# A Mamba stage on one core: the outputs of the tile two slots back go in front of the z projection

### Which function is being tuned?

```python
zxbcdt = _rms(x, norm_w) @ in_proj_w            # z | x, B, C | dt
xBC = silu(conv_b + sum(padded[:, k:k+L, :] * conv_w[:, k] for k in range(4)))
dt = softplus(dt + dt_bias); decay = exp(dt * A)
def step(h, inp):                                # per token, 16 heads of 64, state of 128
    dec, u, bt, ct = inp
    h = h * dec[:, :, None, None] + u[..., None] * bt[:, None, None, :]
    return h, einsum('bhpn,bn->bhp', h, ct)
y = ys + D_skip * xh
u = _rms(y * silu(z), gnorm_w)
return resid + u @ out_proj_w
```

### Which lines change?

The outputs of the tile two slots back are issued ahead of the z projection of the slot's own tile, where they came behind it. No instruction is added or taken away, no wait is changed, and the other engines' programs stay as they were.

```diff
                         for b, m in tile_of(t - 4):
                             project_out(b, m, q)
+                    for b, m in tile_of(t - 2):
+                        outputs(b, m)
                     for b, m in tile_of(t):
                         project_z(b, m)
-                    for b, m in tile_of(t - 2):
-                        outputs(b, m)
                     for b in batch_at(t, 3, 1):
                         total_squares(b)
```

### Where does the old version spend its time?

The page is one execution under the profiler, slowest core; times in us unless marked ns, Lnnn a source line. Parts: engine busy times, 40 slices in busy tenths (PEclk is TensorE's granted clock), DMA queues, the critical chain, the costliest instruction groups (busy, mean ns, idle before and its releaser), DMA issues. The chain is left out here.

```text
span 3134.0 us, 48863 instructions
## 1 busy us (share of the span) xinstructions
PE 2979.7 (95%) x17936; PEld 2234.1 (71%) x17936; DVE 2239.1 (71%) x3549; ACT 1505.4 (48%) x3252; POOL 1716.2 (55%) x1597
## 2 busy tenths in 40 slices
PE   8799999994999999999999999999999689999998
PEld 7645555553777887788778877887787567777775
DVE  3288989985877777777777777777777666666543
ACT  2357767765343333333333343334333377666663
POOL 0148899984766676676667666766676311111110
PEclk9999999997999999999999999999999799999999
DMA  5322333332322332223222322232222543444423
GB/s 192 113 70 93 104 107 105 107 110 93 117 88 72 92 117 77 82 91 114 77 86 91 106 86 85 92 106 77 91 94 92 170 133 126 143 148 151 162 69 100
DMA packets 198941, 331.48 MB, mean 106 GB/s; under 512 B 50592, under 2 KB 87072, under 8 KB 198192
## 3 DMA queue, kind: packets, MB, share of 16 engines
q1 hardware_dynamic: 198272, 327.58, 32.6%
q10 hardware_dynamic: 432, 0.79, 0.1%
HBM read 249.98 MB, written 78.32 MB: 105 GB/s over the span
## 5 line engine op out<-in xcount | busy, mean ns | idle before, releaser
L94 PE MATMUL mb_ps<-mb_yh,mb_wih 128*128 128x512 f32 (+1 forms) x1216 | 494.8, 407 | 16.8 <-DVE mb_cv L1159 7.5
L95 PE MATMUL mb_ps<-mb_yl,mb_wih 128*128 128x512 f32 (+1 forms) x1216 | 483.0, 397 | 0.0
L96 PE MATMUL mb_ps<-mb_yh,mb_wil 128*128 128x512 f32 (+1 forms) x1216 | 482.0, 396 | 0.0
L1317 POOL TENSOR_TENSOR mb_xw<-mb_xp,shared 128x192 f32<-128x192 f32 x256 | 214.6, 855 | 352.4 <-DVE shared L1197 251.7
L1159 DVE SCALAR_TENSOR_TENSOR mb_cv<-mb_ps,shared,mb_cv 128x511 f32<-128x511 f32 (+2 forms) x480 | 355.8, 741 | 57.0 <-ACT mb_cv L1029 44.9
L1724 POOL TENSOR_TENSOR l_sc<-l_sc,l_rs 128x616 f32<-128x616 f32 x64 | 77.9, 1217 | 515.6 <-DVE l_rs L1702 515.6
L1324 POOL TENSOR_TENSOR shared<-shared,mb_g 128x512 f32<-128x512 f32 x256 | 324.7, 1289 | 0.0
L1197 DVE TENSOR_TENSOR_SCAN shared<-shared,first_eyes 128x512 f32<-128x512 f32 x256 | 317.0, 1274 | 0.2 <-DMA shared<-scratch_decay 0.2
L1330 POOL TENSOR_TENSOR shared<-mb_ct,shared 128x384 f32<-128x384 f32 x256 | 296.3, 1177 | 0.0
L94 PEld LDWEIGHTS mb_ps<-mb_yh,mb_wih 128*128 128x128 f32 (+1 forms) x1216 | 224.0, 184 | 85.9 <-DVE mb_cv L1159 14.5
L1309 POOL TENSOR_TENSOR shared<-shared 128x512 f32<-128x512 f32 x128 | 164.9, 1288 | 214.5 <-DVE shared L1168 214.5
(11 more groups left out here) (238 smaller groups left out, 7388.8 us busy)
## 6 DMA issues: line engine op xcount, KB each, us to landing
shared<-scratch_decay SPq DMA_DIRECT2D x128, 512.0 KB, 5.3
shared<-scratch_prefix SPq DMA_DIRECT2D x128, 384.0 KB, 4.1
first_x<-in_xT SPq DMA_DIRECT2D x64, 256.0 KB, 2.7
l_xb<-in_x SPq DMA_DIRECT2D x64, 256.0 KB, 3.2
scratch_y<-l_y SPq DMA_DIRECT2D x64, 256.0 KB, 3.5
first_y<-scratch_y SPq DMA_DIRECT2D x64, 256.0 KB, 4.6
scratch_o<-first_y SPq DMA_DIRECT2D x64, 256.0 KB, 4.7
early_o_in<-scratch_o SPq DMA_DIRECT2D x64, 256.0 KB, 5.8
```

Source lines behind the costliest of these rows:

```text
L94: e.matmul(out, w[0], x[0], start=start, stop=False)
L95: e.matmul(out, w[0], x[1], start=False, stop=False)
L96: return e.matmul(out, w[1], x[0], start=False, stop=stop)
L1317: e.tensor_tensor(xw[:, :, cols], xp[:, i % 2, 0:TQ - 1, cols], gm[:, i % GR, j, P - 1:LATE:P].unsqueeze(2).broadcast_to([P, TQ - 1, 64]), ...
```

### How long did it take before?

| | before |
|---|---|
| median of 3 runs | 3135.29 us (3134.2 to 3138.45) |
| the profiled execution, its own time | 3135.84 us |
| its span in the profile | 3134.0 us |
| PE busy with matmuls | 2979.7 us (95%), 17936 matmuls |
| VectorE (DVE) busy | 2239.1 us (71%) |
| GpSimd (POOL) busy | 1716.2 us (55%) |
| ScalarE (ACT) busy | 1505.4 us (48%) |
| granted TensorE clock, mean | 0.98 |

### Did it help?

The kernel now needs 1.8% more time.

The changed kernel takes 3191.6 us (median of 4 runs, 3190.23 to 3195.27) against 3136.87 us for the kernel before in the same series: ratio 1.0179, 95% interval 1.0163 to 1.0194.

The account below looks back on a forecast made before the run. TensorE was taken to bound the Mamba part. From 3135.3 us, 33 us for the row starts and 27 us for the slot ends gave 3195 us, range 3168 to 3214 us.

Parts of the forecast that it names:

- The carry wait: Slot m = 0: moved outputs hold TensorE until VectorE's state carry ends, 2.2 us lost in each of 15 rows, 33 us.
- The step that nothing gives the loss back: Slot m = 0: nothing later in the slot gives the 2.2 us back, since TensorE is the bound.
- The slot ends: Six slots in each of 16 rows, z now last: 0.17 us plus about 0.11 us, 0.28 us each, 27 us.
- The silu wait: Slot ends: next slot's transposes of x go into z's bank and wait for ScalarE's silu, 0.17 us.
- The exchange as a rival: Every slot alike: other changes between large and small matmuls, unhidden weight loads; row start put back, about 3185 us; no chance given.
- The gain on the other engines: Earlier outputs let VectorE join sooner, but TensorE waits for none of that; no size given.

### Why the time rose, and where the forecast was right and wrong

The main cause is one slot in nine, the one in which a row begins. (A row takes nine slots of the pipeline, m = 0 to 8.) There the outputs need the state carry of the last tile of the row before, and VectorE makes it behind the convolution of B and the join. In front of the z projection, the outputs stop TensorE 2.6 to 2.7 us for it, where z had waited 0.40 us. With that slot alone put back the kernel took 3153.35 us instead of 3191.6 us; with that slot alone changed it took 3182.06 us, against 3136.7 us before.

- **Direction and size.** The forecast was 3195 us, slower with 0.93. Measured: 3191.6 us. The total is close by luck in part: two terms that were too large, by 9 and 8 us, stand against one of 13 us that was missing.
- **The carry wait.** Forecast: 2.2 us in each of 15 rows, 33 us, and nothing given back later. With the outputs moved in the slot m = 0 alone, that slot grew by 2.2 us in rows at full clock, as forecast. With the whole change it grew from 14.43 to 16.44 us, 2.0 us, as the convolution of B ends 0.18 us sooner in it (last point). But the next slot fell from 8.41 to 8.00 us: a wait of TensorE for ScalarE's copy of the Gram matrix, 2.7 us in 16 times before, is 0.2 us in one after, since ScalarE is not delayed by TensorE's stand. (Counted from start to start, the six matmuls ahead of that wait took 1.81 us and now take 1.48, the four behind it 0.41 and now 0.35.) The step that nothing gives the loss back, as TensorE is the bound, failed; net it is 1.6 us a row, 24 us.
- **The clock.** The forecast put it at nothing, without a reason. In 9 of 15 rows the clock fell to 0.50 after the stand and the outputs took about 3.1 instead of 1.68 us: rows of 109.8 instead of 108.3 us, some 13 us in all. Filling the stand with a second, useless x projection kept the clock at 1.00 in every row and brought the time to 3181.37 us, although TensorE then does more.
- **The slot ends.** Forecast: with z at the end of a slot TensorE waits for ScalarE's silu (0.17 us), and z's first matmul behind small ones is slower (0.11 us); 0.28 us in six slots of each row, 27 us. Both exist, and the sum was mis-sized in its count. The silu wait, 0.19 us from the state matmuls to behind the transposes, falls due in the slots m = 3, 5, 6 and 7: m = 2 had it before, and ahead of m = 4 eight small matmuls (the sums of squares) cover it. With the transposes moved behind the x projection, m = 5 to 7 fell from 11.65 to 11.34 us, and m = 4 did not change. The exchange of large and small blocks costs 0.09 us in m = 2, 4, 5, 6 and 7. The row from which the forecast took the 0.50 us of z's first matmul did not show its reason: there z stands behind large matmuls and a wait of 0.40 us. Together it is 1.25 us a row, 19 us, and with the row start put back the whole rest of the change cost 16.7 us.
- **The exchange as a rival.** As the main cause it is ruled out: in all seven slots alike it would have left six sevenths of the loss, 47 of 55 us, with the row start put back; 16.7 us stayed.
- **The gain on the other engines.** The forecast had it that TensorE waits for nothing that VectorE makes sooner. That missed by a little: with the row start put back the slot m = 0 took 14.25 us instead of 14.43, since z waited 0.2 us for the convolution of B instead of 0.4. That is 2.7 us in 15 rows. Why VectorE ends it sooner was not traced.

Added up for 15 rows: 24 + 13 + 15 times 1.25 = 56 us, beside the 55.3 us that the trace shows from the first row to the last.

### What carries over to other kernels?

On an engine that works in program order, ask of a moved block not only what it waits for in the usual slot, but also in the slot at each seam of the pipeline: here one slot in nine made most of the loss. Read from the trace when its last input is made, and which work of the producer stands ahead of it. Look also at what the moved block used to cover, since its going can uncover a short wait in every slot, and count a stand of TensorE with the lower clock that may follow.

### What was not expected of the hardware?

Behind stands of 2.6 to 2.8 us the granted clock fell to 0.50 for about 3 us, but not in every row: 9 of 15 with the whole change, 12 of 15 with the row start alone. Rows with the same stand differ by about 1.5 us for that reason. It is not left to chance: with the whole change the rows follow one pattern twice over (fallen, full, fallen, full, fallen, fallen, full) and begin it again, and with the row start alone one row at full clock is followed by four fallen ones, three times. This points to the moment at which a stand comes, not to its length; what sets the pattern was not tried. And 180 more large matmuls, put into the stand, made the kernel 10 us faster.
